# Cross-attention steps with the scores of the third and fourth head issued ahead of the product with V

## The chip, the cores and the metric

The kernel runs on one core of a Trainium2 chip. The metric is device time in microseconds (us) of one execution, from its first to its last instruction on that core with what lies around it. PE is the tensor engine (matmuls and transposes by matmul), PEld its weight loads, DVE the vector engine, ACT the scalar engine, POOL the general engine, SP the engine that issues most DMAs. The engines run side by side, each through its own program, and meet at semaphores.

## The reference, cut to what matters

A decoder layer on 16 sequences of 100 tokens with 256 features, in float32: a state-space block, cross-attention, and a mixture of 8 experts, each followed by a residual and a layer norm. The change lies in cross-attention:

```python
qh = _split_heads(q @ wq + bq)      # 16 heads of 16 features, 100 queries
kh = _split_heads(k @ wk + bk)      # 361 keys from the context
vh = _split_heads(v @ wv + bv)
logits = jnp.einsum('bhqd,bhkd->bhqk', qh, kh) / jnp.sqrt(jnp.asarray(DEPTH, jnp.float32))
logits = logits + mask * -1000000000.0
attn = jax.nn.softmax(logits, axis=-1)
out = jnp.einsum('bhqk,bhkd->bhqd', attn, vh)
out = out.transpose(0, 2, 1, 3).reshape(q.shape[0], -1, D)
return out @ wo + bo
```

## The kernel before

The program has three stages one after the other: `stage_a` (the state-space block), `stage_b` (cross-attention and, spread over its last sequences, the routing of tokens to experts), `stage_c` (the experts). Only `stage_b` is touched.

`stage_b` goes through the 16 sequences in order. Each engine has its own function `body(seq, s)`, and `sequences` (under it `lead` and `tail`) runs it: sequences 0 and 1 written out, 2 to 9 in a loop with two sequences a turn (so that 2, 4, 6 and 8 open a turn), 10 to 15 written out. `s` is the sequence's parity, which picks one of two buffers of K, V, Q. A sequence has 4 steps (`SPS`), a step 4 heads (`HG`), numbered 0 to 3 below.

What a step j does, by engine:

- PE, `scores` (L1688, its matmul L1692): one matmul, 64 x 100 against 64 x 362, per head, into score bank `s_ps[h % 2]`. There are two banks, so head 2 needs the bank that head 0's maximum has read and head 3 that of head 1 (semaphore `s_taken`).
- DVE, `mask_and_max` (L1537): adds the mask, writes the masked scores to `prob`, and takes each row's maximum. After the four heads `finish_step` makes their negative, `nmx` (L1550).
- ACT, `exps` (L1461): four exponentials with `nmx` as bias; after the second it copies the third block of the turned probabilities of the step before (L1452), and in steps 1 and 2 it copies a half of the next K (L1444) ahead of the fourth.
- PE, `turn` (L1705): in step j, 12 transposes of the probabilities of step j - 1, in three blocks of keys (128, 128, 105), into `t_ps`. It waits for all four exponentials of step j - 1 (`p_ready`).
- DVE copies the first two blocks to `pT` (L1545), ACT the third (L1452).
- PE, `times_v` (L1719): the product of V with the copied `pT`. In step j it multiplies the probabilities of step j - 2, so steps 0 and 1 finish the sequence before. It waits for the copies by DVE (`pt_vector`) and ACT (`pt_scalar`).

Beside that, every sequence has small work in fixed places of PE's order, in two further banks: `spread_inv` (L1729, step 0: the inverse sums spread over partitions), `keys` (L1676, steps 1 and 2: K of the sequence after next), `project` (L1738, step 1), `values` (L1684, steps 2 and 3: V of the next sequence), in step 3 the first two scores of the next sequence, `turn_x2` (L1745) and `logits` (L1753). DVE has the counterparts: `inverse_sums` (L1558), `normalise_o` (L1563), `residual` (L1569 to L1575), `low_k` (L1589, the low part of K, behind ACT's copy of the high part), `normalise` (L1579, L1581), `copy_v` (L1526), `copy_x2T` (L1585), and in two places of the last six sequences the routing (`route.compare`, `route.choose`, `route.place`), whose count PE makes.

PE's order within a step is written out by hand in its `body` (L1784): the product, the scores of heads 2 and 3, the transposes, the scores of heads 0 and 1 of the next step, and then the small work. The waits sit in the helpers; a wait stops everything behind it on that engine:

```python
def scores(seq, s, j, h):
    wait(pe, s_taken, seq.count(HEADS, HG * j + h - 1))
...
def times_v(seq, s, j):
    pe.wait_ge(pt_vector, seq.count(2 * SPS, 2 * (j - 1)))
    pe.wait_ge(pt_scalar, seq.count(SPS, j - 1))
```

SP's loads hang on these too: `load_q` waits until all scores of a sequence are made (`s_full`), `load_k` for K's way through memory.

Of the kernel before, what the change touches and what calls it, by code (L numbers as in the profile page):

```python
# [1128 lines left out]
def wait(eng, semaphore, value):  # L1129

    if not isinstance(value, int) or value > 0:
        eng.wait_ge(semaphore, value)
# [50 lines left out]
def stage_b(pr, x1, shared, q_rows, q_stored, k_rows, ident, lg, w1, w1_loaded, w_loaded, ctx_loaded, route, cleared,  # L1183
# [8 lines left out]
    with ExitStack() as ctx:  # L1192
# [127 lines left out]
        def first(seq):  # L1320
            return isinstance(seq.it, int) and 2 * seq.it + seq.s == 0

        def batch_at(seq, later):

            if isinstance(seq.it, int) and seq.b - later in BATCH_AT:
                return BATCH_AT.index(seq.b - later)
            return None
# [332 lines left out]
        def _(pe):  # L1660
# [4 lines left out]
            def acquire(seq, name):  # L1665
                _, i, before = seq.use(name)
                wait(pe, misc_free[i], before)
                return seq.bank(name)

            def keys(seq, s, name, o, loaded):  # L1670

                if o == 0:
                    pe.wait_ge(ctx_loaded[s], loaded)
                bank = acquire(seq, f"{name}K{o}")
                for c in range(DC):
                    ins = pe.matmul(bank[:, 0:KEYS], wk[:, c, o * P:(o + 1) * P], ctxT[:, s, c],  # L1676
                                    start=(c == 0), stop=(c == DC - 1))
                ins.then_inc(misc_full, 1)

            def values(seq, s, n):  # L1680
                at, rows = KCH[n]
                bank = acquire(seq, f"V{n}")
                for c in range(DC):
                    ins = pe.matmul(bank[0:rows, 0:D], ctxT[:, s, c, at:at + rows], wv[:, c],  # L1684
                                    start=(c == 0), stop=(c == DC - 1))
                ins.then_inc(misc_full, 1)

            def scores(seq, s, j, h):  # L1688
                wait(pe, s_taken, seq.count(HEADS, HG * j + h - 1))
                u, w, i = h % 2, 2 * (j // 2) + h // 2, j % 2  # L1690
                rows, at = slice(u * PARTS * HD, (u + 1) * PARTS * HD), 2 * w + i
                pe.matmul(s_ps[u][0:STEPS, 0:KEYS_EVEN], q4[rows, s, at], k4[rows, s, at],  # L1692
                          start=True, stop=True).then_inc(s_full, 1)

            def turn(seq, j, n):

                if n == 0:
                    pe.wait_ge(p_ready, seq.count(SPS, j))
                if n < len(KCH) - 1:
                    wait(pe, pt_vector, seq.count(2 * SPS, 2 * (j - 2) + n + 1))  # L1700
                else:
                    wait(pe, pt_scalar, seq.count(SPS, j - 1))
                at, rows = KCH[n]
                for h in range(HG):
                    ins = pe.transpose(t_ps[n][0:rows, h * STEPS:(h + 1) * STEPS], prob[:, (j + 1) % 2, h, at:at + rows],  # L1705
                                       ident[0:STEPS, 0:STEPS])
                ins.then_inc(t_full, 1)
# [5 lines that stand above are left out]
                jj = (j - 2) % SPS  # L1713
                if jj == 0:
                    wait(pe, o_ready, seq.count(1))
                c, i = jj // 2, jj % 2
                for n, (_, rows) in enumerate(KCH):
                    for h in range(HG):
                        ins = pe.matmul(o_ps[PAIR * h:PAIR * (h + 1), c * STEPS:(c + 1) * STEPS],  # L1719
                                        v[0:rows, s, n, HG * c + h, i:i + 2].rearrange("p a r -> p (a r)"),  # L1720
                                        pT[0:rows, j % 2, n, h * STEPS:(h + 1) * STEPS],
                                        start=(n == 0 and i == 0), stop=(n == len(KCH) - 1 and i == 1))
                ins.then_inc(pv_done, 1)

            def spread_inv(seq):
                pe.wait_ge(wide_ready, seq.count(1))
                bank = acquire(seq, "R")
                for j in range(DC):
                    ins = pe.matmul(bank[:, j * STEPS:(j + 1) * STEPS],  # L1729
                                    inv_wide[:, HEADS // DC * j:HEADS // DC * (j + 1)].rearrange("p h r -> p (h r)"),  # L1730
                                    ident[0:STEPS, 0:STEPS], start=True, stop=True)
                ins.then_inc(misc_full, 1)

            def project(seq):
                pe.wait_ge(o_ready, seq.count(1))
                bank = acquire(seq, "proj")
                for j in range(DC):
                    ins = pe.matmul(bank[0:STEPS, 0:D], oT[:, j], wo[:, j], start=(j == 0), stop=(j == DC - 1))  # L1738
                ins.then_inc(misc_full, 1)

            def turn_x2(seq):
                pe.wait_ge(x2_ready, seq.count(1))
                bank = acquire(seq, "xT")
                for c in range(DC):
                    ins = pe.transpose(bank[:, c * STEPS:(c + 1) * STEPS], x2[:, c * P:(c + 1) * P],  # L1745
                                       ident[0:STEPS, 0:STEPS])
                ins.then_inc(misc_full, 1)

            def logits(seq):
                seq.wait_freed(pe, "xT")  # L1750
                bank = acquire(seq, "lg")
                for c in range(DC):
                    ins = pe.matmul(bank[0:STEPS, 0:8], x2T[:, c], wg[:, c], start=(c == 0), stop=(c == DC - 1))  # L1753
                ins.then_inc(misc_full, 1)

            def first_scores(seq, s):

                pe.wait_ge(k_loaded[s], half_spreads(seq))
                pe.wait_ge(q_loaded[s], half_spreads(seq))
                for h in range(2):  # L1760
                    scores(Seq(seq.it, seq.s + 1), s, 0, h)
# [22 lines left out]
            def body(seq, s):  # L1784
                before = not first(seq)

                Seq(seq.it, seq.s - 1).wait_freed(pe, "V2")
                for j in range(SPS):
                    if j >= 2:
                        times_v(seq, s, j)  # L1790
                    elif before:
                        times_v(seq, 1 - s, j)
                    scores(seq, s, j, 2)
                    scores(seq, s, j, 3)
                    if j or before:
                        for n in range(len(KCH)):
                            turn(seq, j, n)

                    if j < SPS - 1:
                        scores(seq, s, j + 1, 0)  # L1800
                        scores(seq, s, j + 1, 1)
                    if j == 0 and before:
                        spread_inv(seq)
                        i = batch_at(seq, 1)
                        if i is not None:
                            route.count(pe, acquire(seq, "pos"), i).then_inc(misc_full, 1)
                    if j in (1, 2) and seq.makes(2):
                        keys(seq, s, "", j - 1, seq.it * 16 + 32)
                    if j == 1 and before:
                        project(seq)  # L1810
                    if j == 2 and seq.makes(1):
                        values(seq, 1 - s, 0)
                    if j == 3:
                        if seq.makes(1):
                            values(seq, 1 - s, 1)
                            values(seq, 1 - s, 2)
                            first_scores(seq, 1 - s)
                        if before:
                            turn_x2(seq)
                            logits(seq)  # L1820

            def tail(seq):
# [7 lines left out]
                logits(seq)  # L1830

            sequences(pe, lead, body, tail)


# [441 lines left out]
```

## Time and profile before

| | us |
|---|---|
| median of 3 runs (lowest, highest) | 1184.49 (1182.11, 1189.27) |
| the profiled execution | 1183.48 |
| its span, first to last instruction | 1181.5 |
| `stage_a` up to 500 us: PE busy, DVE busy | 370.36, 404.12 |
| `stage_b` from 500 to 885 us: PE busy, DVE busy | 330.36, 286.26 |
| 885 to 905 us (last routing): PE busy, DVE busy | 2.85, 10.95 |
| `stage_c` from 905 us: PE busy, DVE busy | 261.78, 69.18 |

A line of the timeline gives the start from the span's beginning, the time from start to end, the engine, the source line, the operation, what it writes and reads (tiles by name, shapes as partitions x elements), how many instructions of that form follow one another, and in brackets how long the engine stood idle before it and what released it. `w` stands for several tiles in one large buffer (`prob`, `pT`, V), `early` for another such buffer. A PE instruction's end is modelled, and the next one may start before it. PEclk is the clock granted to PE as a share of 2.4 GHz; 0.50 is 1.2 GHz.

### The profile page before, as it was taken

Reading aid. Unit: us, or ns where it says so; the run is one execution under the profiler, and the core shown is the slowest. Engines: PE = TensorE matmul, PEld = TensorE weight load, DVE = VectorE, ACT = ScalarE, POOL = GpSimd, SP = SyncE. Lnnn points to the kernel's source line nnn. Section 1 sums busy time; section 2 is a strip of 40 time slices with the busy share of each in tenths; the row PEclk is TensorE's granted clock in tenths of the full one; section 3 lists DMA queues with packets and bytes.
Section 4 is the critical chain, followed back from the end, with each engine's and each line's share of the span. In section 5 each row is a group of like instructions: output and inputs, shape, how many; then the busy total and the mean of one; then the engine's idle time right before and its main releaser. Section 6 shows DMA issues by size and latency. Waiting matters only on the chain. (4 is left out here: it accounts for less than half of the span.)

```text
span 1181.5 us, 19123 instructions
## 1 busy us (share of the span) xinstructions
PE 965.3 (82%) x5792; PEld 665.2 (56%) x5793; DVE 770.5 (65%) x1632; ACT 542.3 (46%) x1402; POOL 524.2 (44%) x337
## 2 busy tenths in 40 slices
PE   6676768787886877769999999898863999999987
PEld 2332334343433433436666666666643999999975
DVE  4498989897999788348887878688753222222215
ACT  3457434753575354236565656465430322222222
POOL 0668877889789998100000000044043333333420
PEclk9599888988988988969998989799765999999998
DMA  3800362243206401367666557467616111111115
GB/s 103 286 16 2 112 219 91 64 179 134 84 14 222 122 0 56 127 205 217 212 190 213 193 174 235 145 194 222 234 30 212 32 36 36 36 36 36 36 33 166
DMA packets 96404, 146.20 MB, mean 124 GB/s; under 512 B 28952, under 2 KB 85676, under 8 KB 94172
## 3 DMA queue, kind: packets, MB, share of 16 engines
q1 hardware_dynamic: 87276, 133.45, 35.0%
q0 software_dynamic: 3584, 7.51, 1.9%
q10 hardware_dynamic: 5488, 4.57, 1.2%
q8 instruction: 27, 0.44, 0.2%
q14 instruction: 29, 0.24, 0.1%
HBM read 94.81 MB, written 50.69 MB: 123 GB/s over the span
## 5 line engine op out<-in xcount | busy, mean ns | idle before, releaser
L1105 PE MATMUL y_ps<-hb,ident 128*128 128x400 f32 x512 | 223.7, 574 | 109.4 <-POOL hb L729 99.0
L721 POOL TENSOR_TENSOR hb<-w,Bs 128x1600 f32<-128x1600 f32 x64 | 229.9, 3594 | 42.7 <-DVE w L1001 38.5
L1105 PEld LDWEIGHTS y_ps<-hb,ident 128*128 128x128 f32 x512 | 102.6, 213 | 219.6 <-POOL hb L729 136.2
L847 ACT ACTIVATE dA<-w,decay 128x400 f32<-128x400 f32 x256 | 141.9, 587 | 156.9 <-DVE hb L977 107.7
L1461 ACT ACTIVATE w<-w,nmx 100x361 f32<-100x361 f32 x256 | 150.7, 590 | 113.3 <-DVE nmx L1550 113.3
L729 POOL TENSOR_TENSOR hb<-hb,Cs 128x800 f32<-128x800 f32 x64 | 127.1, 1985 | 62.2 <-DVE hb L969 62.1
L1537 DVE CUSTOM_DVE_ANT_0 w<-s_ps,early 100x361 f32<-100x361 f32 x256 | 126.2, 530 | 40.0 <-PE s_ps L1692 36.2
L2025 ACT ACTIVATE hT<-hT_ps,b1c 128x128 f32<-128x128 f32 x256 | 69.5, 383 | 175.4 <-PE hT_ps L2168 175.4
L1416 POOL COPY early<-inv 100x256 f32<-100x256 f32 x16 | 6.4, 399 | 297.1 <-DVE inv L1558 297.1
L2168 PEld LDWEIGHTS hT_ps<-xTt,early 128*128 128x128 f32 x1024 | 122.0, 196 | 3.4 <-issue 1.9
L2168 PE MATMUL hT_ps<-xTt,early 128*128 128x128 f32 x1024 | 122.4, 279 | 1.3 <-DVE xTt L2091 1.3
L969 DVE TENSOR_TENSOR_SCAN dA<-dA,hb 128x800 f32<-128x800 f32 x64 | 116.1, 1815 | 8.5 <-ACT dA L847 8.5
L969 DVE TENSOR_TENSOR_SCAN hb<-dA,hb 128x800 f32<-128x800 f32 x64 | 116.0, 1812 | 5.1 <-POOL hb L721 3.8
L2179 PE MATMUL y_ps_c<-w,hT 128*128 x512 | 115.9, 380 | 0.8 <-DVE y_sb L2111 0.8
L2179 PEld LDWEIGHTS y_ps_c<-w,hT 128*128 128x128 f32 x512 | 94.9, 190 | 12.7 <-issue 1.2
L1996 POOL DMA_INDIRECT y_rows<-y_sb,y_slot x32 | 31.4, 980 | 144.4 <-DVE y_sb L2116 144.4
L1705 PE MATMUL t_ps<-ident,w 100*128 100x100 f32 (+1 forms) x768 | 91.1, 274 | 2.0 <-ACT w L1461 1.1
L1705 PEld LDWEIGHTS t_ps<-ident,w 100*128 100x128 f32 (+1 forms) x768 | 79.8, 165 | 15.5 <-issue 10.5
L1692 PE MATMUL s_ps<-k,q 64*100 64x362 f32 x256 | 66.0, 429 | 18.2 <-DVE mx L1537 14.1
L2111 DVE TENSOR_TENSOR y_sb<-y_ps_c,b 128x256 f32<-128x256 f32 x32 | 13.6, 425 | 102.3 <-PE y_ps_c L2179 102.3
L1545 DVE COPY w<-t_ps 128x400 f32<-128x400 f32 x128 | 67.8, 570 | 4.1 <-PE t_ps L1705 2.9
L977 DVE TENSOR_TENSOR hb<-dA,Cs 128x800 f32<-128x800 f32 x64 | 63.5, 992 | 4.4
(282 smaller groups left out, 1382.5 us busy)
## 6 DMA issues: line engine op xcount, KB each, us to landing
k_rows<-k_sb SPq DMA_DIRECT2D x128, 181.0 KB
k<-k_rows SPq DMA_DIRECT2D x16, 1448.0 KB, 6.5
Bs<-bc_rows SPq DMA_DIRECT2D x16, 800.0 KB, 5.4
Cs<-bc_rows SPq DMA_DIRECT2D x16, 800.0 KB, 7.5
w<-in_L_ffn_W SPq DMA_DIRECT2D x16, 512.0 KB
xe<-zeros SPq DMA_DIRECT2D x8, 935.2 KB
q<-q_rows SPq DMA_DIRECT2D x16, 400.0 KB
early<-in_ctxT SPq DMA_DIRECT2D x16, 361.0 KB, 5.3
```

The lines of the kernel that those rows point to most:

```text
L721: pool.tensor_tensor(hb[:, V % HB_RING:V % HB_RING + 2], du[:, q % 2, half(gp)].unsqueeze(1).to_broadcast(shape), Bs[:, n:n + 2].unsqueeze ...
L729: pool.tensor_tensor(hb[:, V % HB_RING], hb[:, V % HB_RING], Cs[:, n].unsqueeze(1).to_broadcast([P, HALF, QT]), ALU.mult).then_inc(hc_pool, 1)
L847: ins = act.activation(dA[V % 2][:, i * QT:(i + 1) * QT], delta[:, q % 2, g], ACT.Exp, scale=decay[:, g, n:n + 1])
L969: dve.tensor_tensor_scan(h if by_pool(V) else decays, decays, h, 0.0, ALU.mult, ALU.add).then_inc(scan_done, 1)
L1105: ins = pe.matmul(y_ps[i][:, 0:QT], ident[:], hb[:, V % HB_RING, i], start=False, stop=(n == STATES - 1))
L1461: ins = act.activation(prob[:, j % 2, h], prob[:, j % 2, h], ACT.Exp, bias=nmx[:, j % 2, h:h + 1], accum_out=rsum[:, s, head_of(j, h):head ...
L1537: dve.tensor_tensor_reduce(prob[:, j % 2, h], s_ps[h % 2][0:STEPS, 0:KEYS], mask[:], 1.0, -3.0e38, ALU.add, ALU.max, mx[:, j % 2, h:h + 1] ...
L1545: dve.tensor_copy(pT[0:rows, (j + 1) % 2, n], t_ps[n][0:rows, 0:HG * STEPS]).then_inc(pt_vector, 1)
L1705: ins = pe.transpose(t_ps[n][0:rows, h * STEPS:(h + 1) * STEPS], prob[:, (j + 1) % 2, h, at:at + rows], ident[0:STEPS, 0:STEPS])
L2025: ins = act.activation(hT[:, s, f], hT_ps[s][f // 4][:, (f % 4) * P:(f % 4 + 1) * P], ACT.Gelu, bias=b1c[:, s, f:f + 1])
L2168: ins = pe.matmul(hT_ps[s][f // 4][:, (f % 4) * P:(f % 4 + 1) * P], w1_tile[:, s, c, f * P:(f + 1) * P], xTt[:, s, c], start=(c == 0), sto ...
L2179: ins = pe.matmul(y_ps[:, 0:D], hT[:, 1 - s, c], w2[:, bass.ds(e, 1), c, :].rearrange("p a d -> p (a d)"), start=(c == 0), stop=(c == FC - 1))
```

## The change

The two calls of `scores` for heads 2 and 3 stand ahead of the product instead of behind it, in every step of every sequence. The sets of instructions, their operands and their semaphore counts are the same; only PE's order differs.

```diff
--- before.py
+++ after.py
@@ -1786,12 +1786,12 @@
 
                 Seq(seq.it, seq.s - 1).wait_freed(pe, "V2")
                 for j in range(SPS):
+                    scores(seq, s, j, 2)
+                    scores(seq, s, j, 3)
                     if j >= 2:
                         times_v(seq, s, j)
                     elif before:
                         times_v(seq, 1 - s, j)
-                    scores(seq, s, j, 2)
-                    scores(seq, s, j, 3)
                     if j or before:
                         for n in range(len(KCH)):
                             turn(seq, j, n)
```

## Rows read from the trace of the kernel before

**Rows 1.** Windows, 500 to 885: busy (x count) of PE, PEld, DVE, ACT, POOL; PEclk; DMA
```profile
500.00:885.00 385.00, 330.36 (x3114) 234.33 (x3114) 286.26 (x975) 209.31 (x672) 53.19 (x85) 0.88 0.60 190
```

**Rows 2.** Waits between 540 and 860 us: us in total, times, longest
```profile
DVE w L1537 <- PE s_ps L1692: 33.0, 32, 5.6
...
PE o_ps L1719 <- ACT w L1452: 12.1, 13, 1.0
PE s_ps L1692 <- DVE mx L1537: 11.0, 11, 4.2
```

**Rows 3.** Timeline of sequence 5, steps 0 and 1, PE, DVE and ACT
```profile
618.61 0.54 DVE L1537 CUSTOM_DVE_ANT_0 w<-s_ps,early 100x361 f32<-100x361 f32 x1
...
619.13 0.72 PE L1719 MATMUL o_ps<-w 128*32 128x100 f32 x24
...
619.78 0.41 PE L1692 MATMUL s_ps<-k,q 64*100 64x362 f32 x2
...
620.12 1.27 PE L1705 MATMUL t_ps<-ident,w 100*128 100x100 f32 x12
...
620.39 0.53 DVE L1537 CUSTOM_DVE_ANT_0 w<-s_ps,early 100x361 f32<-100x361 f32 x1 [0.62 <-PE s_ps L1692]
...
621.33 0.52 PE L1692 MATMUL s_ps<-k,q 64*100 64x362 f32 x2
621.51 0.17 DVE L1550 TENSOR_SCALAR nmx<-mx 100x4 f32<-100x4 f32 x1
...
622.89 0.47 ACT L1452 COPY w<-t_ps 105x400 f32<-105x400 f32 x1
...
623.50 0.72 PE L1719 MATMUL o_ps<-w 128*32 128x100 f32 x24 [1.04 <-ACT w L1452]
...
624.65 1.95 PE L1705 MATMUL t_ps<-ident,w 100*128 100x100 f32 x12
```

**Rows 4.** Timeline of sequence 4, which opens a loop turn, steps 0 and 1
```profile
598.45 0.72 PE L1719 MATMUL o_ps<-w 128*32 128x100 f32 x24 [0.21 <-issue]
598.49 0.54 DVE L1537 CUSTOM_DVE_ANT_0 w<-s_ps,early 100x361 f32<-100x361 f32 x1 [0.82 <-issue]
...
599.87 1.28 PE L1705 MATMUL t_ps<-ident,w 100*128 100x100 f32 x12
...
602.82 0.73 PE L1719 MATMUL o_ps<-w 128*32 128x100 f32 x24 [0.72 <-ACT w L1452]
...
603.98 1.27 PE L1705 MATMUL t_ps<-ident,w 100*128 100x100 f32 x12
```

**Rows 5.** Timeline of sequence 4, steps 2 and 3, DVE and PE
```profile
608.02 0.59 DVE L1589 SCALAR_TENSOR_TENSOR k_sb<-misc_b,early,k_sb 128x361 fp32r<-128x361 f32 x1 [0.52 <-ACT k_sb L1444]
...
609.82 0.54 DVE L1537 CUSTOM_DVE_ANT_0 w<-s_ps,early 100x361 f32<-100x361 f32 x1
...
610.42 0.86 PE L1692 MATMUL s_ps<-k,q 64*100 64x362 f32 x2 [0.36 <-DVE mx L1537]
...
612.75 0.53 DVE L1537 CUSTOM_DVE_ANT_0 w<-s_ps,early 100x361 f32<-100x361 f32 x1
...
613.48 0.72 PE L1719 MATMUL o_ps<-w 128*32 128x100 f32 x24
...
614.54 1.27 PE L1705 MATMUL t_ps<-ident,w 100*128 100x100 f32 x12
```

**Rows 6.** Timeline of sequence 11, step 0, PE, at the first routing
```profile
753.25 1.07 PE L1692 MATMUL s_ps<-k,q 64*100 64x362 f32 x2 [4.18 <-DVE mx L1537]
754.26 2.30 PE L1705 MATMUL t_ps<-ident,w 100*128 100x100 f32 x12
```

**Rows 7.** Windows of 2 us, PE: length, busy (x count), PEclk, DMA share, GB/s
```profile
560.00:562.00 2.00, 1.90 (x28) 0.55 1.01 289
...
688.00:690.00 2.00, 1.47 (x30) 0.98 0.96 333
```

**Rows 8.** Timeline of sequence 6, step 1, PE
```profile
646.88 0.73 PE L1719 MATMUL o_ps<-w 128*32 128x100 f32 x24 [0.94 <-ACT w L1452]
```

## The prediction

> **What bounds the kernel now.** I read the time by stages first: cross-attention lies between 500 and 885 us, a third of the span, and nothing outside it is edited. In it PE is busy 330 of 385 us and VectorE 286 [rows 1], so neither is simply full; the next view must be who waits for whom. Between 540 and 860 us VectorE's mask-and-maximum waits 33.0 us for scores in 32 places. PE's two largest waits are 12.1 us ahead of the product with V (for ScalarE's copy of the third block of turned probabilities) and 11.0 us ahead of scores (for a free score bank) [rows 2]. PE and VectorE wait for each other, in turn.
>
> The timeline of one sequence shows where. I count sequences 0 to 15, steps 0 to 3, and call heads 0, 1 of a step the A scores and heads 2, 3 the B scores. In sequence 5, step 0, PE does the product (619.13, 0.65 us to the next instruction), the B scores (619.78, 0.34), the transposes (620.12, 1.21) and the A scores of step 1 (621.33); then it stands still for 1.04 us until 623.50. VectorE meanwhile stands 0.62 us ahead of 620.39, for B scores queued behind the product [rows 3]. What ends last, however, is PE's own order: behind the transposes of step 1 PE hardly stops until its wait of 0.36 us for a score bank in step 2, at 610.42 of sequence 4 [rows 5]. So an earlier B score is worth only what it moves of PE's next waits.
>
> **The change part by part.** No instruction is added or removed: the 16 score matmuls of a sequence and the 24 product matmuls of a step keep their sizes. No DMA, POOL or SP instruction moves in its queue; the next load of q, which waits for a sequence's last score, may only start up to 0.65 us sooner. What is new is an order on PE: a B score needs the bank that A's maximum frees, and PE runs its matmuls in program order, so the product, the transposes and the next A scores are now queued behind that wait. Three delays are needed, all from rows. From the start of a maximum to the score that reuses its bank: 609.82 to 610.42, 0.60 us; the second score follows 0.45 us later (the pair then takes 0.86 us, [rows 5], where a pair issued at once takes 0.41, [rows 3]), and the next PE instruction about 0.33 after that, as behind a whole pair (619.78 to 620.12, [rows 3]). From a score's start on PE to its maximum: 619.78 to 620.39, 0.60 [rows 3]. From nmx to the third copy 1.38 (621.51 to 622.89), from that copy to the product 0.61 (to 623.50) [rows 3].
>
> *An ordinary sequence, steps 0 and 1* [rows 3]. VectorE's first maximum starts at 618.61, before PE is free at 619.13. The first B score can start at 619.21, the second at 619.67, the product at 620.00, the transposes at 620.65: 0.53 later than the 620.12 of now. The third maximum runs at 619.82 instead of 620.39, so nmx comes 0.57 earlier, at 620.94, and the third copy would let the product of step 1 go at 622.93. But the A scores of step 1 follow the transposes, at 621.86, their maximum starts at 622.46, the B scores at 623.06 and 623.52, the product at 623.85, the transposes at 624.50. That is 0.15 before the 624.65 of now. Of the 1.04 us wait nearly all is paid back in new short ones.
>
> *Steps 2 and 3* [rows 5]. VectorE is 1.09 us early at its third maximum of step 1 (623.66, where now product and score put it at 623.50 + 0.65 + 0.60 = 624.75 [rows 3]), but then waits for K: its low part of K (608.02) is held 0.52 us by ScalarE's copy, which moves with the earlier exponentials until PE's K matmuls limit it again. I take 0.5 off: the maximum at 609.82 comes at 609.32, the A scores of step 3 at 609.92 in place of 610.42. The transposes of step 2 are done at 610.06 now (610.42 less 0.36) and would be at 609.91, so not more. In step 3 the maxima start at 612.25 and 612.70; PE arrives at 612.98, gives the first B score at once and the second at 613.30, the product at 613.63, the transposes at 614.28 instead of 614.54. So 0.24 of the 0.5 is lost again and the sequence ends 0.26 us early. Bounds: -0.5 if step 3 loses nothing, +0.1 if the low part of K gets no earlier (-0.15 + 0.24). I take -0.26 for nine sequences (2, 3, 5, 7, 9, 10, 12, 13, 14): -2.3 us.
>
> *Sequences that open a turn of the loop* [rows 4]. VectorE is late there (0.82 us of idle with no releaser) and its first maximum is at 598.49, when PE already stands at the product (598.45). The B scores can then start at 599.09 and 599.55, where now they start behind the product, at 598.45 + 0.65 = 599.10: nothing is won for VectorE, and the product, which now hides under this wait, costs 0.65 behind it: transposes at 600.53 for 599.87. By the same steps the transposes of step 1 start at 604.37 for 603.98 (+0.39); the wait at 610.42 absorbs that, and step 3 gives +0.28. Bounds 0 and +0.65; I take 0.28 for sequences 4, 6, 8 and for 1, where VectorE is late too: +1.1.
>
> *Sequences 11 and 15, where VectorE routes tokens first.* PE now does the product, then waits 4.18 us for the first bank until 753.25, and at half clock goes through (the transposes take 2.30 in place of 1.27) [rows 3, 6]. The product moves behind the wait and loses its cover: 0.65 at full clock to 1.3 at half; the transposes' ratio gives 1.18. Twice that: +2.4. The work behind it is PE's in an unbroken row, so I take it whole.
>
> Sum: -2.3 + 1.1 + 2.4 = +1.2 us. With every term at its end: 9 x -0.5 + 0 + 1.3 = -3.2, and 0.9 + 2.6 + 2.6 = +6.1.
>
> **The clock.** The granted clock falls to half three times outside the routing sequences, first at 560 and last just before 690, each time around the wait at step 1 [rows 7]. Such a sequence is longer: from its step 1 to the next one's 23.38 us (623.50 to 646.88) where an undisturbed one has 20.68 (602.82 to 623.50) [rows 3, 4, 8], so 2.7 each, 8.1 for three at most. The change shortens PE's longest wait in most sequences and puts a new one of 0.64 (598.45 to 599.09) into the others. I leave the count at three; the ends are -8.1 with none, and with one more in each of the four late sequences +10.8.
>
> The Trainium skill, "TensorE: Matmul & The Clock Gate", section "A second HAM failure mode: psum-queue depth-cycling", speaks against the change here: many small idle gaps between groups of matmuls make the clock swing between its two levels, 1.2 and 2.4 GHz. By it more and shorter holds mean more falls. This trace bears it out in three sequences only; the others have the same wait and keep 2.4 GHz. The rule's outcome is the last rival below.
>
> **The rivals.**
> 1. *Slower: PE is held at the head of the step and VectorE's lead is not passed on.* Place: the B scores of steps 0 and 3. Price: 0.53 + 0.24 = 0.77 us in each of 13 sequences, and 2.4 in the routing ones: +12.4, 1195.9. It decides from the point where the maximum at 609.82 comes no earlier. For it: the low part of K depends on PE's own K matmuls, which come after the delayed transposes [rows 5]. Against: PE's wait of 1.04 us takes up the 0.53 [rows 3].
> 2. *Faster: the mutual wait dissolves.* All of the 12.1 us ahead of products goes, and of the 11.0 ahead of scores what is not routing (11.0 less two of about 4.18, the second taken as long, an estimate: 2.6) [rows 2, 6]: -14.7, 1168.8. For it: VectorE's 33.0 us are three times as much. Against: the walk above, in which new waits of 0.45 replace it.
> 3. *The B scores come no earlier.* As in the late sequences everywhere, with the lateness absorbed: only the routing term is left, 1185.9. For it: a bank is freed by VectorE, not by PE.
> 4. *The clock.* No fall: 1176.6 (1184.7 - 8.1). One more in each late sequence: 1195.5 (1184.7 + 10.8). That three of some thirteen sequences with the same wait fell [rows 7] speaks for chance, and for neither.
>
> **How the numbers follow.** The profiled execution took 1183.48 us for a span of 1181.5; the sum makes 1184.7 of it. The median of the runs is 1184.49, 1.0 above; with that 1185.7. I give 1185.0, between them. Forecast 0.58; rival 3 0.10; no fall of the clock 0.06; rival 2 0.12; rival 1 0.09; more falls 0.05. About 1%, 12 us, is what a measurement of this kernel can tell from no change. Faster: rival 2, 0.12. Slower: rival 1 and more falls stand at that bound, so half of the two, 0.07, and 0.05 of the forecast's own tail, 0.12. The same: 0.76. The likeliest's own range, the sum with two falls more or fewer beside its ends, is 1175 to 1196. The given range is 1171 to 1197: it leaves out most of rival 2 and the worse half of rival 1 and of the falls, under 0.2.
>
> **What would show it.** Right: in an ordinary sequence the B scores of step 0 start about 0.1 us behind the logits and 0.45 apart, VectorE's 0.62 us wait and the one in step 1 are gone or under 0.2, PE's wait ahead of the product of step 1 is gone and two waits of 0.1 to 0.4 ahead of B scores stand in its place; PE's total wait for VectorE's maxima grows while that for ScalarE's copy falls to nearly nothing; a sequence takes 20.4 us from step 1 to step 1 instead of 20.7; at the routing waits the transposes come one product later. Wrong: sequences of 20 us or less (VectorE was the bound all along), or of 21.3 and more (rival 1), or another number of falls of the clock, which by itself moves the time by 2.7 us apiece.

## The result, and the profile after

| | before | after |
|---|---|---|
| median of 20 executions each, on one chip, us | 1184.58 | 1207.74 |
| lowest and highest | 1178.76, 1192.96 | 1186.05, 1224.15 |
| the profiled execution | 1183.48 | 1216.98 |
| its mean granted clock | 0.902 | 0.867 |

The ratio after to before is 1.0089, with a 95% interval of 1.0058 to 1.012; it is taken over the executions near each kernel's fastest, while the medians of all executions differ by 2.0%. Times 1184.58 the ratio makes 1195.1 us. So the change is slower, by 0.9% by the one measure and 2.0% by the other. The times of after follow, roughly, the mean granted clock of the execution: 1186.05 us at 0.896, 1198.38 at 0.887, 1208.40 at 0.873, 1224.15 at 0.858. Eighteen of its twenty executions took longer than the longest of before.

The first thing to read is the stage. This is the window of cross-attention after, whose end now lies at 921 (length; busy of PE, PEld, DVE, ACT, POOL; PEclk; DMA):

```profile
500.00:921.00 421.00, 377.13 (x3114) 266.44 (x3114) 291.83 (x974) 213.70 (x672) 53.25 (x85) 0.79 0.54 174
```

Beside [rows 1] the stage is 36 us longer, with the same 3114 PE instructions. PE is busy 46.8 us more, VectorE 5.6. The granted clock is 0.79 where it was 0.88. That is the whole result in one line: PE does the same work, longer. Two of the page's costliest groups say it by instruction, beside one that stayed (line, engine, operation, count | busy, mean ns | idle before). Before:

```profile
L1705 PE MATMUL t_ps<-ident,w 100*128 100x100 f32 (+1 forms) x768 | 91.1, 274 | 2.0 <-ACT w L1461 1.1
...
L1692 PE MATMUL s_ps<-k,q 64*100 64x362 f32 x256 | 66.0, 429 | 18.2 <-DVE mx L1537 14.1
```

After:

```profile
L1537 DVE CUSTOM_DVE_ANT_0 w<-s_ps,early 100x361 f32<-100x361 f32 x256 | 126.3, 530 | 35.2 <-PE s_ps L1692 31.0
...
L1705 PE MATMUL t_ps<-ident,w 100*128 100x100 f32 (+1 forms) x768 | 106.6, 304 | 1.2 <-ACT w L1461 1.1
...
L1692 PE MATMUL s_ps<-k,q 64*100 64x362 f32 x256 | 80.8, 469 | 23.2 <-DVE mx L1537 19.1
```

The transposes take 304 ns each for 274, the scores 469 for 429. VectorE's mask-and-maximum has not changed (530 ns in both): it doesn't slow with PE's clock.

**The waits did what the walk said.** The waits of after between 540 and 860 us (in total, times, longest):

```profile
DVE w L1537 <- PE s_ps L1692: 25.2, 35, 4.4
...
PEld s_ps L1692 <- DVE mx L1537: 17.3, 57, 0.9
...
PE s_ps L1692 <- DVE mx L1537: 7.7, 8, 4.9
```

Of [rows 2], PE's 12.1 us of waiting for ScalarE's copy has no row any more: it is gone from the list. VectorE's 33.0 us for scores are 25.2. PE's own wait for VectorE's maxima is 7.7 here for 11.0, but this window ends ahead of the second routing sequence of after; over the whole run it grew, from 14.1 us to 19.1 (the lines of L1692 above), as was said. The weight loads of the scores were held 35 times before:

```profile
PEld s_ps L1692 <- DVE mx L1537: 18.5, 35, 4.4
```

Now it is 57 times, for 0.9 us at most: more holds, and shorter ones. And where the clock stays up the steps look as drawn. This is the timeline of after, sequence 13, steps 0 and 1, PE and VectorE, to lay beside [rows 3]:

```profile
838.05 0.52 PE L1753 MATMUL misc_b<-early,x2T_b 128*100 128x8 f32 x4 [0.46 <-DVE x2T_b L1585]
...
838.59 0.77 PE L1692 MATMUL s_ps<-k,q 64*100 64x362 f32 x2
...
839.16 0.53 DVE L1537 CUSTOM_DVE_ANT_0 w<-s_ps,early 100x361 f32<-100x361 f32 x1
...
839.29 0.72 PE L1719 MATMUL o_ps<-w 128*32 128x100 f32 x24
...
839.95 1.27 PE L1705 MATMUL t_ps<-ident,w 100*128 100x100 f32 x12
...
842.37 0.86 PE L1692 MATMUL s_ps<-k,q 64*100 64x362 f32 x2 [0.19 <-DVE mx L1537]
...
842.97 0.53 DVE L1537 CUSTOM_DVE_ANT_0 w<-s_ps,early 100x361 f32<-100x361 f32 x1 [0.20 <-PE s_ps L1692]
...
843.15 0.72 PE L1719 MATMUL o_ps<-w 128*32 128x100 f32 x24
```

VectorE's third maximum of step 0 (839.16) has no wait in front of it, where it had 0.62; PE's wait of 1.04 ahead of the product of step 1 (843.15) is one of 0.19 ahead of its B scores. The products of step 1 stand at 822.83, 843.15 and 863.23: 20.32 and 20.08 us a sequence.

**But in sequence after sequence the clock fell.** The same place of after in the loop, the head of sequence 3, PE alone:

```profile
580.28 0.52 PE L1753 MATMUL misc_b<-early,x2T_b 128*100 128x8 f32 x4 [0.46 <-DVE x2T_b L1585]
580.79 0.86 PE L1692 MATMUL s_ps<-k,q 64*100 64x362 f32 x2
581.58 1.06 PE L1719 MATMUL o_ps<-w 128*32 128x100 f32 x24
582.57 2.30 PE L1705 MATMUL t_ps<-ident,w 100*128 100x100 f32 x12
```

and its windows (length, PE busy, PEclk, DMA share, GB/s):

```profile
580.00:582.00 2.00, 1.67 (x22) 0.95 0.82 211
582.00:584.00 2.00, 2.00 (x25) 0.50 0.91 245
...
594.00:596.00 2.00, 2.00 (x11) 0.63 0.00 0
596.00:598.00 2.00, 2.00 (x38) 1.00 0.32 75
```

The operations are those of sequence 13, but the transposes take 2.30 us for 1.27. The clock goes from 2.4 to 1.2 GHz during the product that follows wait, logits and B scores, and comes back only at 595. In windows of 2 us through the whole stage the falls of after begin at 556, 580, 608, 632, 660, 684, 710, 734 and 758: one at the head of step 0 of each sequence from 2 to 10. Sequences 12 to 14 have the same head and keep 2.4 GHz. Before had three in that stretch, all at step 1. The DMA engines are busy around the fall (0.82 and 0.91 of the time), but hardly less so from 838 to 842 us in sequence 13, at full clock (0.73 and 0.88), so they don't tell the two apart. What the falls cost is read from the starts of the inverse-sum spread (L1729) in sequences 2 and 10, eight sequences apart. Before:

```profile
558.37 0.69 PE L1729 MATMUL misc_b<-ident,early 100*128 100x100 f32 x4
...
730.54 0.69 PE L1729 MATMUL misc_b<-ident,early 100*128 100x100 f32 x4
```

After:

```profile
560.44 1.18 PE L1729 MATMUL misc_b<-ident,early 100*128 100x100 f32 x4
...
762.82 1.18 PE L1729 MATMUL misc_b<-ident,early 100*128 100x100 f32 x4
```

172.17 us have become 202.38. These 30.2 us are nearly all of the 33.5 by which the two profiled executions differ.

### The profile page after: what moved, and what is told of

Its sections match the earlier page's. It is cut to its first block and busy times, and to the rows that moved or that the text cites. A ratio compares the mean times of both kernels' runs of the same rounds, so it can differ in the third digit from the quotient of the medians.

```text
span 1215.0 us, 19130 instructions
## 1 busy us (share of the span) xinstructions
PE 1012.4 (83%) x5792; PEld 697.7 (57%) x5793; DVE 774.8 (64%) x1632; ACT 546.7 (45%) x1402; POOL 524.3 (43%) x337
## 5 line engine op out<-in xcount | busy, mean ns | idle before, releaser
L1705 PE MATMUL t_ps<-ident,w 100*128 100x100 f32 (+1 forms) x768 | 106.6, 304 | 1.2 <-ACT w L1461 1.1
L1705 PEld LDWEIGHTS t_ps<-ident,w 100*128 100x128 f32 (+1 forms) x768 | 93.9, 188 | 13.6 <-issue 12.0
L1692 PE MATMUL s_ps<-k,q 64*100 64x362 f32 x256 | 80.8, 469 | 23.2 <-DVE mx L1537 19.1
L1676 PE MATMUL misc_b<-early 128*128 128x361 f32 x128 | 61.1, 614 | 12.2 <-DMA early<-in_ctxT 8.7
```

## The experiments

Each edit is shown against the kernel before. Each batch ran on one chip beside runs of the kernel before. One execution of each kernel is traced, and falls are counted in that one. "Lengths" are the times from one spread of inverse sums to the next.

### First batch: which step's new order brings the falls down

**e1: the new order in all steps but step 0.**

```diff
                 for j in range(SPS):
+                    if j > 0:
+                        scores(seq, s, j, 2)
+                        scores(seq, s, j, 3)
                     if j >= 2:
...
-                    scores(seq, s, j, 2)
-                    scores(seq, s, j, 3)
+                    if not (j > 0):
+                        scores(seq, s, j, 2)
+                        scores(seq, s, j, 3)
```

> Step 0 alone goes back to the old order; in steps 1 to 3 the scores of heads 2 and 3 stay ahead of the product. Theory A (the head of step 0: held scores directly behind the transposes of x2, PE's 0.46 us wait and the 8-column logits make one long weak stretch, and there the clock falls): falls of the clock go back to about three, ordinary sequences take 20.3 to 20.7 us, time 1174 to 1186 us. Theory B (every hold at the head of a step adds to the falls, wherever it is): three of four holds remain, most sequences still fall, 1195 us or more. Theory C (the falls come from how the sequences' length lies to the clock's own rhythm, not from a place): no clear change from the kernel after, 1190 to 1220 us.

Measured: median 1189.30 (1184.38 to 1199.63, 10 executions) against 1184.12 of before; ratio 1.0068 (1.0022 to 1.0113). By the medians, each against its own before, it gives back 18 of the 23 us that the whole change costs, so most of the loss needs step 0's new order; but it is no gain over before either, and by the ratios it isn't told apart from the whole change (1.0068 and 1.0089, with intervals that overlap). Two falls in the profiled execution between 540 and 741 us, both now in step 1, 2 to 3 us behind the spread; two more follow, at 785 and 809, in step 1 as well. The place and the count are theory A's, the time is not.

**e2: the new order in step 0 alone.** The same diff with `j == 0` for `j > 0`.

> The new order in step 0 alone; steps 1 to 3 as before. Theory A: the falls of the kernel after are all here, at the same place behind the logits, in most sequences of the loop; 1195 to 1225 us, as slow as the kernel after or slower, since the gains of steps 1 and 2 are missing. Theory B: one hold in four, few falls, 1183 to 1193 us. Theory C: a scatter like that of the kernel after.

Measured: median 1183.82 (1177.72 to 1209.60, 11 executions), ratio 1.0000 (0.9954 to 1.0046). Two executions took 1209.5 us, nine 1178 to 1192: the one program ran either way. The profiled execution (1209.49) is one of the two. The row of granted clock by slices on its page (tenths of full speed):

```profile
PEclk9599889998988989978878887779955999999998
```

On e1's page the same row, of an execution of 1184.38 us:

```profile
PEclk9599889999998988969899999788865999999998
```

All seven falls of e2 between 540 and 741 us are at the head of step 0, as in after. So the new order of step 0 alone can bring the falls. Judged by the times it does so in two executions of eleven, so it takes the other steps' new order too to bring them nearly every time, as in after. The expected time was missed, and the place was right.

**e3: the new order in steps 1 and 2 alone.** The same diff with `j in (1, 2)`.

> The new order in steps 1 and 2 alone, where PE's waits of 1.04 and 0.36 us lie; steps 0 and 3 as before. Theory A: falls as before or fewer, and the 0.24 us that step 3 loses is kept: sequences of 20.1 to 20.5 us, time 1170 to 1183 us. Theory B: half of the holds, 1188 to 1200 us. Theory C: scatter as after.

Measured: median 1188.28 (1174.19 to 1200.49, 10 executions), ratio 1.0011 (0.9965 to 1.0056). In the profiled execution (1192.10) ordinary sequences without a fall take 20.0 to 20.1 us, shorter than before's 20.4 to 20.7, and still the whole isn't faster, for there are seven falls between 540 and 741, six of them in step 1. Theory A said few falls and 1170 to 1183 us; the time is theory B's. The timeline of e3, sequence 2, PE:

```profile
557.24 0.69 PE L1729 MATMUL misc_b<-ident,early 100*128 100x100 f32 x4
558.73 0.86 PE L1692 MATMUL s_ps<-k,q 64*100 64x362 f32 x2 [0.80 <-DVE mx L1537]
559.52 0.95 PE L1719 MATMUL o_ps<-w 128*32 128x100 f32 x24
```

A wait of 0.80 us, two scores held apart, and the product behind them already slows.

**e4: one B score ahead of the product, the other behind it, in all steps.**

```diff
                 for j in range(SPS):
+                    scores(seq, s, j, 2)
                     if j >= 2:
...
-                    scores(seq, s, j, 2)
                     scores(seq, s, j, 3)
```

> In every step the score of head 2 ahead of the product and that of head 3 behind it, so that the product lies in the 0.45 us for which the second bank is held. Theory A: step 0's weak stretch ends after one score, falls are few, 1174 to 1190 us. Theory B: the longer half of every hold is gone, also few falls. Theory C: scatter as after. Against the kernel after at full clock: the transposes of step 0 start 0.1 to 0.4 us sooner.

Measured: median 1202.21 (1193.18 to 1207.72, 4 executions), ratio 1.0158 (1.0063 to 1.0253). Between 540 and 741 four falls, all at the head of step 0. A half measure has most of the loss by the medians (18 us), where theory A said 1174 to 1190 us.

What follows from the four: where step 0 keeps the old order (before, e1, e3) the falls lie in step 1, all but one of twelve; where a B score stands ahead of the product in step 0 (after, e2, e4) they lie at the head of step 0, every one. Two weak places, then, and the order of step 0 decides which of them is in force. At the head of step 0 the thin work (short waits, narrow or held-apart matmuls) is the logits with their 0.46 us wait and the two B scores held apart; in step 1 it is the wait there (1.04 before, 0.8 in e1 and e3, 0.19 in after). No hold by itself accounts for the times: those that theory A named were missed in all four, and what held of it is the place. Nor does either place bring a fall each time: sequence 5 of e3 waits 0.79 us at step 1 and keeps full clock, and before falls in sequences 2, 5 and 8, with waits of 0.94 to 1.04 us in 3, 6, 7, 9 and 10 as well.

### Second batch: filling the thin places

If the thin stretch brings the clock down, useless work in it should keep it up. The edits of this batch put a matmul of two arrays that lie there anyway into the bank that the next real matmul overwrites. From its start to the next instruction 0.6 us pass, and nothing uses what it computes.

```diff
+            def fill(bank, times):
+                for _ in range(times):
+                    pe.matmul(bank[:, 0:D], wk[:, 0, 0:P], wv[:, 0], start=True, stop=True)
+
             def logits(seq):
-                seq.wait_freed(pe, "xT")
                 bank = acquire(seq, "lg")
+                fill(bank, 1)
+                seq.wait_freed(pe, "xT")
```

**f1: the order of before, with one such matmul ahead of the logits and two behind the spread.** The edit above, and

```diff
+                        if i is None:
+                            fill(acquire(seq, "K0" if seq.makes(2) else "proj"), 2)
```

> The order of the kernel before, plus matmuls without use (128 x 128 against 256 columns, about 0.48 us each, into banks that the next real matmul overwrites): one ahead of the logits, where PE waits 0.46 us, and two behind the spreading of the inverse sums, where it waits 1.04 us. Theory A' (PE's idle and weak stretches at the turn of a sequence make the clock fall, wherever exactly they lie): the falls outside the routing sequences go from three to none or one, sequences stay at 20.7 us, 1174 to 1182 us. Theory C (the falls come with the sequences' rhythm and filling does not matter): the matmuls only cost, 1184 to 1195 us.

Measured: median 1176.42 (1172.22 to 1183.59, 10 executions) against 1187.16; ratio 0.9925 (0.9886 to 0.9965). No fall outside the routing.

**f2: the order of after, with one ahead of the logits, one at the head of step 0 and one behind the spread.**

```diff
                 for j in range(SPS):
+                    if j == 0 and before:
+                        fill(acquire(seq, "R"), 1)
+                    scores(seq, s, j, 2)
+                    scores(seq, s, j, 3)
...
+                        if i is None:
+                            fill(acquire(seq, "K0" if seq.makes(2) else "proj"), 1)
```

> The order of the kernel after, with the same useless matmuls: one ahead of the logits, one at the head of step 0, one behind the spreading of the inverse sums. The last two cost some 0.4 and 0.3 us a sequence, since only part of them lies in waits. Theory A': few falls, sequences of 20.6 to 21.2 us, 1178 to 1190 us, so 20 us or more below the kernel after although work was added. Theory C: as many falls as after, 1205 to 1225 us.

Measured: median 1176.97 (1173.14 to 1186.29, 10 executions), ratio 0.9963 (0.9917 to 1.001). No fall outside the routing either. So f1 and f2 compare the two orders, with three fillings in each loop sequence, at full clock. The fillings cost nearly nothing, less than was expected: from sequence 6 to 7, where before and f4 (below) keep full clock too, the length is 20.56 in before and 20.57 in f1, 20.46 in f4 and 20.47 in f2. The spreads of sequences 2 and 10, first f1:

```profile
560.30 0.69 PE L1729 MATMUL misc_b<-ident,early 100*128 100x100 f32 x4
...
726.50 0.69 PE L1729 MATMUL misc_b<-ident,early 100*128 100x100 f32 x4
```

then f2:

```profile
562.82 0.69 PE L1729 MATMUL misc_b<-ident,early 100*128 100x100 f32 x4
...
728.91 0.69 PE L1729 MATMUL misc_b<-ident,early 100*128 100x100 f32 x4
```

166.20 and 166.09 us: eight loop sequences are worth 0.1 us to the new order. Without its falls it is neither a gain nor a loss.

**f3: the new order in steps 1 and 2, one matmul ahead of the logits and one behind the spread.** The order of e3 with f2's fillings but that at the head of step 0.

> The new order in steps 1 and 2 alone, with one useless matmul ahead of the logits and one behind the spreading of the inverse sums. Theory A': few falls and sequences of 20.0 to 20.4 us, 1166 to 1178 us, faster than both kernels. Theory C: as the same order without them, 1180 to 1200 us.

Measured: median 1171.12 (1166.52 to 1177.89, 4 executions), ratio 0.9870 (0.9807 to 0.9933). The eight sequences take 163.98 us (563.11 to 727.09), 2.2 less than f1. This is the part of the reorder that does bring something, once the clock is held: e3 had it too, and lost it to the falls. One fall is left outside the routing, at 806 in sequence 13, where PE stood 1.65 us for a load of the context.

**f4: the order of after with the one matmul ahead of the logits, nothing else.** The edit at the head of this batch, and the change.

> The order of the kernel after with the one useless matmul ahead of the logits alone, in PE's wait of 0.46 us, so free. If the stretch from the second half of step 3 to the held scores of step 0 is what brings the falls (theory A), most of them go: 1176 to 1192 us. If every weak place counts, about half of the loss stays: 1190 to 1205 us. Theory C: 1200 us or more.

Measured: median 1178.64 (1176.22 to 1183.39, 10 executions), ratio 0.9951 (0.9917 to 0.9984); by the medians 29 us less than after. The timeline of f4, heads of sequences 3 and 4, PE (L1751 is the filling, L1758 the logits):

```profile
575.95 0.39 PE L1745 MATMUL misc_b<-ident,w 100*128 100x100 f32 x2
576.20 0.70 PE L1751 MATMUL misc_b<-early 128*128 128x256 f32 x2
576.80 0.52 PE L1758 MATMUL misc_b<-early,x2T_b 128*100 128x8 f32 x4
577.31 0.86 PE L1692 MATMUL s_ps<-k,q 64*100 64x362 f32 x2
578.10 0.72 PE L1719 MATMUL o_ps<-w 128*32 128x100 f32 x24
578.75 1.28 PE L1705 MATMUL t_ps<-ident,w 100*128 100x100 f32 x12
...
597.32 0.52 PE L1758 MATMUL misc_b<-early,x2T_b 128*100 128x8 f32 x4
598.69 0.86 PE L1692 MATMUL s_ps<-k,q 64*100 64x362 f32 x2 [0.85 <-DVE mx L1537]
599.49 0.72 PE L1719 MATMUL o_ps<-w 128*32 128x100 f32 x24
600.14 2.14 PE L1705 MATMUL t_ps<-ident,w 100*128 100x100 f32 x12
```

The logits start 0.85 us behind the start of `turn_x2`, where without the filling they start 0.84 behind it (837.21 to 838.05 in after, sequence 13): it costs nothing, for PE would have stood still. With it the head of sequence 3 keeps full clock. The one fall that is left outside the routing is at the head of sequence 4, where VectorE is late and PE waits 0.85 us for the first B bank too.

### Third batch: place or amount, and the best of it

**g1: the order of after, with the same matmul where PE has no gap, ahead of the first V matmul of step 2.**

```diff
                 bank = acquire(seq, f"V{n}")
+                if n == 0:
+                    for _ in range(1):
+                        pe.matmul(bank[:, 0:D], wk[:, 0, 0:P], wv[:, 0], start=True, stop=True)
```

> The order of the kernel after, with the same useless matmul of 0.48 us a sequence moved from the logits' wait to step 2, ahead of the first values, where PE is never idle. Theory A' (the weak stretch at the turn of the sequence decides): the falls stay, sequences of 24 to 26 us in the loop, 1200 to 1230 us. Theory C (a sequence of another length falls out of step with the clock, wherever the work is added): the falls go as they did with the matmul ahead of the logits, 1178 to 1192 us.

Measured: median 1201.58 (1198.75 to 1224.44, 4 executions) against 1186.33; ratio 1.0102 (1.0059 to 1.0146). The falls are there again at the heads of step 0, though fewer than in the traced execution of after, which took 17 us longer: four between 540 and 741 us (556, 580, 608 and 738), in sequences 2, 3, 4 and 10, and none in 5 to 9. The timeline of g1, head of sequence 4 (L1695 the scores, L1722 the product, L1708 the transposes):

```profile
605.67 0.52 PE L1756 MATMUL misc_b<-early,x2T_b 128*100 128x8 f32 x4 [0.46 <-DVE x2T_b L1585]
607.03 0.86 PE L1695 MATMUL s_ps<-k,q 64*100 64x362 f32 x2 [0.85 <-DVE mx L1537]
607.83 0.72 PE L1722 MATMUL o_ps<-w 128*32 128x100 f32 x24
608.48 2.30 PE L1708 MATMUL t_ps<-ident,w 100*128 100x100 f32 x12
```

As much added work as in f4, and by the ratio (1.0102, for 1.0089 of after) nothing saved: it is the place that counts, not the amount of work in a sequence.

**g2: the new order in steps 1 and 2, filled ahead of the logits alone.**

```diff
+                fill(bank, 1)
+                seq.wait_freed(pe, "xT")
...
+                    if j in (1, 2):
```

> The new order in steps 1 and 2 alone, with the useless matmul ahead of the logits and none at step 1. If the filling ahead of the logits is enough for this order too: 1166 to 1178 us and sequences of 20.0 to 20.3 us, some 0.1 us below those with the second filling. If the head of step 1 is a weak place of its own in this order: some falls remain there, 1178 to 1192 us.

Measured: median 1183.35 (1176.73 to 1199.09, 10 executions), ratio 0.9949 (0.9913 to 0.9985). In the profiled execution (1199.04) seven falls between 540 and 741 us, all in step 1. The filling that heals after leaves this order open, since its weak place is the other one.

**g3: f3 with seven such matmuls at the head of step 0 in the two routing sequences.**

```diff
+                    if j == 0 and before:
+                        fill(acquire(seq, "R"), 0 if batch_at(seq, 1) is None else 7)
```

> As the version with the new order in steps 1 and 2 and two fillings, and seven useless matmuls more (3.4 us) at the head of step 0 of the two routing sequences, where PE waits some 4 us for VectorE. If the clock's fall there comes from that wait and makes the work behind it slow (PE's 12 us behind it run at half clock): both routing sequences get 3 to 6 us shorter, 1158 to 1170 us. If VectorE limits these sequences anyway or the clock falls all the same: no gain, 1168 to 1176 us.

Measured: median 1165.50 (1165.45 to 1170.40, 4 executions), ratio 0.9803 (0.9775 to 0.9832): 2% below before, and the best of all, though its interval overlaps with f3's. The stage window of g3, to lay beside [rows 1]:

```profile
500.00:871.00 371.00, 341.02 (x3200) 239.19 (x3200) 287.28 (x973) 210.19 (x672) 53.04 (x84) 0.92 0.61 198
```

and its timeline at the first routing, to lay beside [rows 6]:

```profile
742.97 3.27 PE L1751 MATMUL misc_b<-early 128*128 128x256 f32 x14
746.17 0.72 PE L1719 MATMUL o_ps<-w 128*32 128x100 f32 x24
747.96 0.85 PE L1692 MATMUL s_ps<-k,q 64*100 64x362 f32 x2 [1.06 <-DVE mx L1537]
748.75 1.51 PE L1705 MATMUL t_ps<-ident,w 100*128 100x100 f32 x12
```

More PE work than before (341.02 us busy for 330.36), and the stage ends 14 us sooner (871 for 885). The routing wait of 4.18 is filled but for 1.06, and the transposes behind it take 1.51 for 2.30. But the clock falls there all the same, only later: it is at 1.2 GHz from 750 to 762. So the time was as expected, but the gain of 3 to 6 us came at the second routing sequence alone: against f3 the first is 1.0 us shorter (25.05 for 26.04 from sequence 10 to 11), the second 4.8 (45.26 for 50.01 from sequence 14 to the last spread).

**g4: g3 without the matmul behind the spread.** The diff leaves out the `if i is None` lines.

> The same with the filling at step 1 left out: the difference to the run with it says what that filling is worth where the routing is filled; within 5 us of it if step 1 is no weak place, 5 to 20 us more if it is.

Measured: median 1180.36 (1173.36 to 1194.05, 10 executions), ratio 0.9936 (0.9904 to 0.9969); five falls between 540 and 741 us, all in step 1. The one matmul in step 1 is worth 15 us by the medians.

## Why the prediction was right in part and wrong in part

The forecast was 1185.0 us, no change. By the ratio it is 1195.1, inside the range of 1171 to 1197; the median of all executions, 1207.7, is beyond the range. That the ratio lies inside owes more to luck than to the sum: the 10 us come from the falls of the clock, the term that the prediction left alone.

1. **The walk through the ordinary sequence: right in its waits, too large in its gain.** PE's wait for ScalarE's copy went, VectorE's 0.62 us went, holds of 0.19 came in their place. At full clock -0.26 us a sequence was forecast. The eight loop sequences of f1 and f2 differ by -0.1 in all (166.20 to 166.09), late and ordinary ones together, where the sum has 5 x -0.26 + 3 x 0.28 = -0.5 for them: nearly nothing in both, but partly because two misses cancel. The five ordinary lengths won 0.08 us each, the three late ones lost 0.09 each. Sequences 12 and 13, written out, went from 20.42 and 20.58 (f1) to 20.18 and 20.19 (f2): -0.24 and -0.39.
2. **The late sequences: too dear.** +0.28 was taken, within 0 and +0.65 (the steps of the ordinary sequence give +0.24 for it: second B score of step 3 at 613.80, transposes at 614.78 for 614.54). The length from sequence 3 to 4, which holds the late head, is 21.28 in f1 and 21.36 in f2: +0.08.
3. **The routing: a little too dear.** +1.2 each was taken. With the fillings the length from sequence 10 to 11 goes from 26.49 to 26.90 and that from 14 to 15 from 24.48 to 25.23: +0.4 and +0.75. In after the product does stand behind the wait, as said (4.93 us there).
4. **The clock: the step that failed.** "I leave the count at three" became nine falls, and another place. The eight sequences lost 202.38 - 166.09 = 36.3 us to them, 4.5 apiece, where 2.7 was priced from falls at step 1: in windows of 1 us a fall at the head of step 0 lasts 11 to 14 us, through steps 0 and 1 (582 to 595 above), and the three of before last 4 to 7. The three falls of before cost 172.17 - 166.20 = 6.0 us, 2.0 each.
5. **Why it failed.** The prediction took the longest wait for the danger, and the change shortens that one. It did put the new hold at the head of step 0 on paper, but only as a term of time. It did not ask what stood in front of it: the logits, four matmuls 8 columns wide behind a wait of 0.46 us, until then followed at once by the product of 24 matmuls. The change puts two scores held apart between them. f4 and g1 show that this stretch is the cause: by the medians the same useless matmul takes 29 us off when it stands in that 0.46 us wait, and 6 where PE has no gap. Which of its parts counts (the narrow logits, the wait, the held scores) was not tried one by one.
6. **The rule that was weighed** (the Trainium skill, "TensorE: Matmul & The Clock Gate", section "A second HAM failure mode: psum-queue depth-cycling") named the right danger: after has more and shorter holds and more falls. The runs bear it out only in part: f4 has the held scores of after in every step and one fall outside the routing, so the number of holds alone doesn't decide. That the price of this rival, 1195.5, is within 1 us of what the ratio gives is luck: it stood for four falls more, of 2.7 us, in the late sequences, where the trace has six more, of 4.5, in late and ordinary ones alike. It had a chance of 0.05, because three of thirteen sequences with the same wait looked like luck. They were not only luck: f1 removes them by filling, and after, e2 and e4 move them by the order.

Rival 2 (the mutual wait dissolves) falls with f1 against f2. Rival 1 (PE held at the head of the step, 0.77 a sequence) falls likewise, since at full clock the hold costs nothing. Rival 3 (the B scores come no earlier) is as near in time to the full-clock comparison as the forecast is, but its mechanism is not there: in sequence 13 of after VectorE's third maximum no longer waits for them.

What stays open is what decides between one execution and the next. e2 fell in two of eleven and was then as slow as after; after's twenty executions cover 38 us. The runs show where the clock can fall and what keeps it up, not why it does so in this execution and not in that, or in this sequence and not in the next: sequences 12 to 14 of after and 5 to 9 of g1 have the same stretch and no fall. Nor was it tried why the orders of steps 1 to 3 make after fall so much oftener than e2.

## What to carry to other kernels

Price a reorder of PE's program by the thin stretches that it makes as well as by its waits: put down, place by place, what PE does on either side of a short hold, and be wary where a few narrow matmuls and held-apart ones come to stand together. A wait that PE has anyway could here be filled with a useless matmul at no cost, and that was worth more than any order; only with the clock held could one see that half of the change (steps 1 and 2) is a small gain. Judge by many executions and by their mean granted clock: one profiled execution of e2 would have told the opposite of its median.

## What the runs showed of the hardware that was not expected

- A fall needed no long gap. At the head of sequence 3 of after PE stands still for 0.46 us and works thinly on either side, and the clock goes from 2.4 to 1.2 GHz and stays there for some 13 us, through windows in which PE is busy 2.00 of 2.00 us.
- The falls come in step with the sequences: nine in a row in after, each back at full clock before the next.
- One program has a spread of 38 us on one chip (after, 1186.05 to 1224.15), roughly in order of its mean clock. g3, with its thin places filled, has three of its four executions within 0.06 us of each other (1165.45, 1165.48, 1165.51); whether the filling does that isn't shown, for f1, filled too, covers 11 us in ten.
